# Earlier normalisations, fewer filler products and an earlier square in an eight-layer transformer kernel

**Profile.** The page is one execution under the profiler, slowest core; times in us unless marked ns, Lnnn a source line. Parts: engine busy times, 40 slices in busy tenths (PEclk is TensorE's granted clock), DMA queues, the critical chain, the costliest instruction groups (busy, mean ns, idle before and its releaser), DMA issues.

```text
span 499.2 us, 11517 instructions; the slowest of 8 cores (496.2 to 499.2 us)
## 1 busy us (share of the span) xinstructions
PE 453.1 (91%) x4746; PEld 278.1 (56%) x4746; DVE 322.8 (65%) x812; ACT 222.4 (45%) x406; POOL 168.7 (34%) x233
## 2 busy tenths in 40 slices
PE   7899988899899989999988998799979997999797
PEld 3466553567446664666635663366753643667545
DVE  6876474785664475765547957789564258895642
ACT  4765322564431205554336523566733235667241
POOL 5682101910100010001010004889721138887331
PEclk9999999999999999999989999999997999999989
DMA  5848100001000000000100000000000000000001
GB/s 125 185 91 256 43 24 5 3 7 27 12 2 0 1 0 1 1 3 11 26 8 1 1 3 0 1 1 3 3 3 0 1 0 1 1 3 3 3 0 43
DMA packets 12056, 11.30 MB, mean 23 GB/s; under 512 B 6066, under 2 KB 9060, under 8 KB 12004
## 3 DMA queue, kind: packets, MB, share of 16 engines
q1 hardware_dynamic: 12004, 10.56, 8.4%
HBM read 8.45 MB, written 0.52 MB: 18 GB/s over the span
## 4 chain that ended last, share of the span: by engine, by line
PE 56%; DVE 29%; ACT 9%; issue 3%; POOL 1%; DMA 1%; SPq 0%; DVEq 0%; POOLq 0%
PE bank_o L745 5%; PE bank_s L717 5%; PE bank_s L732 5%; DVE keys L1649 3%; DVE floored L1654 3%; DVE keys L1642 3%; DVE row_max L823 3%; PE bank_j L362 3%; DVE probs L825 3%; PE bank_o L1121 3%; ACT probs L1554 2%; PE bank_s L1108 2%; PE bank_s L1102 2%; PE bank_s L312 2%; PE bank_o L1719 2%
## 5 line engine op out<-in xcount | busy, mean ns | idle before, releaser
L409 POOL TENSOR_TENSOR root<-var,minus_half 128x4 f32<-128x4 f32 x16 | 16.4, 1028 | 187.9 <-DVE var L385 187.9
L823 DVE TENSOR_REDUCE row_max<-bank_s 128x16 f32<-128x1024 f32 x32 | 39.2, 1223 | 31.6 <-PE bank_s L717 31.4
L793 ACT ACTIVATE probs_t<-bank_s 128x512 f32<-128x512 f32 x64 | 34.7, 595 | 28.6 <-PE bank_s L732 28.6
L1607 POOL TENSOR_TENSOR keys<-keys 128x1024 f32<-128x1024 f32 x16 | 37.9, 2367 | 22.7 <-DVE keys L1649 22.7
L802 ACT ACTIVATE probs<-probs 128x1024 f32<-128x1024 f32 x32 | 33.8, 1057 | 23.1 <-DVE probs L825 23.0
L732 PEld LDWEIGHTS bank_s<-ident,probs 128*128 128x128 f32 x256 | 27.7, 141 | 25.2 <-ACT probs L802 23.6
L320 PE MATMUL bank_o<-idle_operand 128*128 128x512 bf16 x149 | 40.0, 397 | 0.0
L825 DVE TENSOR_TENSOR probs<-bank_s,row_max 128x1024 f32<-128x1024 f32 x32 | 39.2, 1224 | 1.1
L732 PE MATMUL bank_s<-ident,probs 128*128 128x128 f32 x256 | 34.7, 279 | 3.1 <-ACT probs L802 3.0
L745 PE MATMUL bank_o<-values,probs_t 128*64 128x18 f32 x1024 | 35.6, 212 | 0.0
L717 PE MATMUL bank_s<-keys,q_t 64*64 64x512 f32 x256 | 34.4, 596 | 1.3 <-ACT probs_t L793 0.7
(11 more groups left out here) (316 smaller groups left out, 1014.0 us busy)
## 6 DMA issues: line engine op xcount, KB each, us to landing
w<-in_moe SPq DMA_DIRECT2D x3, 512.0 KB, 7.6
w_qkv<-in_wqkv SPq DMA_DIRECT2D x2, 768.0 KB, 7.5
keys<-k_t SPq DMA_DIRECT2D x64, 16.0 KB
w_up<-in_up SPq DMA_DIRECT2D x2, 341.0 KB, 6.4
x<-in_x_in SPq DMA_DIRECT2D x2, 256.0 KB, 4.4
ctx<-in_ctx_t SPq DMA_DIRECT2D x2, 256.0 KB, 4.7
mask<-in_mask_l SPq DMA_DIRECT2D x8, 64.0 KB, 6.7
w_lo<-in_lo SPq DMA_DIRECT2D x2, 256.0 KB, 7.9
```

The costliest lines, as they stand in the source:

```text
L793: act.activation(st.probs_t[:, c * PAIRS // 2:(c + 1) * PAIRS // 2, :], turned_4[:, c, :, :], ACT.Copy).then_inc(pt_ready.sem, 1)
L823: dve.tensor_reduce(st.row_max[:, :], scores_3, AX, ALU.max).then_inc(max_ready.sem, 1)
L1607: pool.tensor_tensor(a, a, crossed_qk, ALU.add).then_inc(rotated.sem, 1)
```

**Starting point.**

- time, median of 3 runs: 502.88 us (502.83 to 502.98)
- the profiled execution's own time: 501.0 us
- its span on the slowest core (core 3): 499.2 us
- TensorE busy: 453.1 us (91%)
- VectorE busy: 322.8 us (65%)
- ScalarE busy: 222.4 us (45%)
- GpSimd busy: 168.7 us (34%)
- mean granted TensorE clock, core 3: 0.983
- the chain that ended last, by engine: PE 56%, DVE 29%, ACT 9%, issue 3%

**Task.**

```python
x = x + L0_xattn(layernorm(x), ctx, ...); x = x + L0_ffn(layernorm(x), ...)   # low-rank experts
x = x + L1_xattn(layernorm(x), ctx, ...); x = x + L1_ffn(layernorm(x), ...)   # mixture of 16 experts
x = x + L2_xattn(layernorm(x), ctx, ...); x = x + L2_ffn(layernorm(x), ...)   # channel mix
x = x + L3_xattn(layernorm(x), ctx, ...); x = x + L3_ffn(layernorm(x), ...)   # two local layers
```

```python
h = shift_token(x)
q, k, v = split(h @ wqkv)
q, k = l2norm(q) * qs, l2norm(k) * ksc
q, k = rotary_xpos(q, k)
x = x + local_attention(q, k, v) @ wo
h = (layernorm(shift_token(x)) * lg + lb) @ w1 + b1
a, g = split(h)
x = x + (a * gelu(g)) @ w2 + b2
```

**Change tried.** The statistics and the scaling of the normalisations ahead of the L1 and L3 attentions become one step of VectorE, with a stride of 4 steps in place of 9, and those attentions start without a lead. Filler products are taken out: most of those in these two normalisations, those ahead of the first transposes of the L1 and L3 attentions in stream 0, those of the gated MLP, and most of those at the start of the local attentions. The gated MLP issues the gate product of the next chunk right behind the up product of this one. In the local attentions the square of the first two tiles goes ahead of the rotation: ScalarE squares as soon as the projection is there, and VectorE's rotation of these tiles waits for the square. ScalarE's GELU table and its exponential table are loaded ahead of the wait for the transposes. The normalisation inside the local layers has a stride of 8 steps in place of 9.

```diff
--- before.py
+++ after.py
@@ -330,7 +330,7 @@
-        def layer_norm(st, rows, to, shift=False, layer=None, query=None, stride=AFTER, idle=(0, 0)):
+        def layer_norm(st, rows, to, shift=False, layer=None, query=None, stride=AFTER, idle=(0, 0), joined=False):
             moved = counting(st, "moved", 1 if shift else 0)
@@ -383,7 +383,8 @@
                     dve.bn_aggr(st.mean_var[:, u, :], parts).then_inc(gathered.sem, 1)
                 dve.wait_ge(gathered.sem, gathered.at(GT))
                 dve.tensor_scalar(st.var_eps[:, :], st.mean_var[:, :, 1], LN_EPS, None, ALU.add).then_inc(gathered.sem, 1)
-                yield
+                if not joined:
+                    yield
                 dve.wait_ge(root_ready.sem, root_ready.at(1))
                 step = InSteps(dve, newton)
@@ -412,6 +413,8 @@
             def scalar(act):
                 yield
+                if layer is not None:
+                    use_table(act, TABLE_GELU)
                 act.wait_ge(xt_in_psum.sem, xt_in_psum.at(1))
                 src = st.bank_j[:, :]
                 if len(to.shape) == 3:
@@ -720,7 +723,7 @@
                     last.then_inc(scored.sem, 1)
                 def turn_probs(u):
-                    if u == 0 and name != "L0" and st.i == 0:
+                    if u == 0 and name == "L2" and st.i == 0:
                         keep_clock(pe, st.bank_o[:, :], 8)
                     if u == GT - 1 and st.i == 1:
                         pe.wait_ge(added.sem, added.at(u - 1))
@@ -1444,12 +1447,21 @@
             def by_half(t):
                 return t.rearrange("p i (h d) -> p i h d", d=LD)
+            FIRST = 2
+
+            def wait_read(pe, t):
+
+                if t < FIRST:
+                    pe.wait_ge(products.sem, products.at(3 * (t + 1)))
+                else:
+                    pe.wait_ge(squared.sem, squared.at(t + 1))
+
             def tensor(pe):
                 def project_qk(t):
                     tokens = h_t[:, t * P:(t + 1) * P]
                     if t:
-                        pe.wait_ge(squared.sem, squared.at(t))
+                        wait_read(pe, t - 1)
                         if t >= 2:
                             pe.wait_ge(shifted.sem, shifted.at(t - 1))
                     pe.matmul(bank_ts[:, 0, :], tokens, w_qkv[l][:, 0:INNER], start=True, stop=True)
@@ -1475,7 +1487,7 @@
                     pe.wait_ge(unit.sem, unit.at(t + 1))
                     if t + 1 < GT:
-                        pe.wait_ge(squared.sem, squared.at(t + 2))
+                        wait_read(pe, t + 1)
                     for c in range(2):
                         for i in range(2):
                             for r in range(LPAIRS // 2):
@@ -1534,25 +1546,36 @@
                                              weights[:, r, :], start=r == 0, stop=r == LPAIRS - 1)
                     last.then_inc(y_ready.sem, 1)
-                keep_clock(pe, bank_ts[:, 0, :], (13, 3)[st.i])
+                keep_clock(pe, bank_ts[:, 0, :], 13 if l == 0 and st.i == 0 else 0)
                 pe.wait_ge(added_before.sem, added_before.at(0))
                 for u in range(GT):
                     last = pe.transpose(bank_p[:, u * P:(u + 1) * P], st.y[:, u, :], ident[:, :])
                 last.then_inc(xt_in_psum.sem, 1)
                 yield from pause(ROUND // 2)
                 wait_loaded(pe, f"local{l}")
-                keep_clock(pe, bank_v[:, :], 4)
+                keep_clock(pe, bank_v[:, :], 4 if l == 0 or st.i == 1 else 0)
                 pe.wait_ge(xt_ready.sem, xt_ready.at(2))
                 pe.wait_ge(copied_16, 4)
                 yield from in_rounds((0, project_qk), (15, project_v), (25, turn_qk), (28, scores), (37, turn_probs), (42, weigh_values), (45, project_o))
             def scalar(act):
                 def square_qk(t):
-                    act.wait_ge(products.sem, products.at(3 * (t + 1)))
+                    if t < FIRST:
+                        act.wait_ge(qk_in_psum.sem, qk_in_psum.at(t + 1))
+                    else:
+                        act.wait_ge(products.sem, products.at(3 * (t + 1)))
                     if t:
                         act.wait_ge(norms.sem, norms.at(2 * t))
                     act.activation(square.rearrange("p (i h) d -> p i (h d)", i=2), bank_ts[:, :, :], ACT.Square)\
                        .then_inc(squared.sem, 1)
+
+                def square_first(t):
+                    if t < FIRST:
+                        square_qk(t)
+
+                def square_later(t):
+                    if t >= FIRST:
+                        square_qk(t)
                 def copy_v(t):
                     act.wait_ge(v_in_psum.sem, v_in_psum.at(t + 1))
@@ -1591,6 +1614,8 @@
                         act.wait_ge(unit.sem, unit.at(t))
                     act.activation(st.l_root[:, :], st.l_log[:, :], ACT.Exp, scale=-0.5).then_inc(l_root.sem, 1)
+                if st.i == 0:
+                    use_table(act, TABLE_EXP)
                 act.wait_ge(xt_in_psum.sem, xt_in_psum.at(1))
                 act.wait_ge(st.edges, 2)
                 act.activation(h_t[0:half, :], bank_p[0:half, :], ACT.Copy).then_inc(xt_ready.sem, 1)
@@ -1598,7 +1623,7 @@
                 src = bank_p[half:P, :].rearrange("p (b t) -> p b t", t=S)
                 act.activation(by_seq[:, :, 1:S], src[:, :, 0:S - 1], ACT.Copy).then_inc(xt_ready.sem, 1)
                 yield from pause(ROUND // 2)
-                yield from in_rounds((4, square_qk), (11, inverse_roots), (15, copy_v), (25, copy_turned_qk), (30, exponential), (37, copy_turned_probs), (42, copy_weighed))
+                yield from in_rounds((0, square_first), (4, square_later), (11, inverse_roots), (15, copy_v), (25, copy_turned_qk), (30, exponential), (37, copy_turned_probs), (42, copy_weighed))
             def gpsimd(pool):
                 def add_crossed(t):
@@ -1635,7 +1660,10 @@
                     return pair[:, :, m, lo:lo + width].unsqueeze(2).broadcast_to([P, 2, LHEADS, width])
                 def rotate(t):
-                    dve.wait_ge(qk_in_psum.sem, qk_in_psum.at(t + 1))
+                    if t < FIRST:
+                        dve.wait_ge(squared.sem, squared.at(t + 1))
+                    else:
+                        dve.wait_ge(qk_in_psum.sem, qk_in_psum.at(t + 1))
                     if t >= 2:
                         dve.wait_ge(qk_turned.sem, qk_turned.at(2 * (t - 1)))
                     a = rotated_qk[t % 2].rearrange("p (i h d) -> p i h d", i=2, d=LD)
@@ -1702,16 +1730,25 @@
             def tensor(pe):
                 pe.wait_ge(xt_ready.sem, xt_ready.at(0))
                 wait_loaded(pe, f"mlp{l}")
-                for c, (at, m) in enumerate(HC):
+                def gate(c):
+                    at, m = HC[c]
                     if c >= 2:
                         pe.wait_ge(gelu_done.sem, gelu_done.at(c - 1))
                     pe.matmul(bank_g[c % 2][0:m, :], w_up1[l][:, HID + at:HID + at + m], st.x_t[:, :],
                               start=True, stop=True).then_inc(g_in_psum.sem, 1)
+
+                def up(c):
+                    at, m = HC[c]
                     if c:
-                        keep_clock(pe, st.bank_o[:, :], 3 if c == 1 and st.i == 0 else 0)
                         pe.wait_ge(gated.sem, gated.at(c))
                     pe.matmul(bank_a[0:m, :], w_up1[l][:, at:at + m], st.x_t[:, :],
                               start=True, stop=True).then_inc(a_in_psum.sem, 1)
+
+                gate(0)
+                for c in range(NC):
+                    up(c)
+                    if c + 1 < NC:
+                        gate(c + 1)
                     yield
                 for c, (at, m) in enumerate(HC):
                     pe.wait_ge(gated.sem, gated.at(c + 1))
@@ -1917,8 +1954,8 @@
             todo.append(prepare_keys(st, "L1"))
             todo.append(layer_norm(st, st.x, st.x_t[:, :], stride=ROUND // 2, idle=(5, 2)))
             todo.append(low_rank_experts(st, low_rank.made))
-            todo.append(layer_norm(st, st.x, st.x_t[:, :], query="L1", idle=(9, 3)))
-            todo.append(cross_attention(st, "L1", scale, mask=masks["L1"], bias_made=low_rank.made))
+            todo.append(layer_norm(st, st.x, st.x_t[:, :], query="L1", stride=ROUND // 4, idle=(1, 1), joined=True))
+            todo.append(cross_attention(st, "L1", scale, mask=masks["L1"], lead=0, bias_made=low_rank.made))
             todo.append(prepare_keys(st, "L2", project=False))
             todo.append(layer_norm(st, st.x, st.x_t[:, :], idle=(7, 2)))
             todo.append(mixture(st, mix_routing))
@@ -1927,12 +1964,12 @@
             todo.append(prepare_keys(st, "L3"))
             todo.append(layer_norm(st, st.x, st.padded[:, :, 1:S + 1], idle=(5, 2)))
             todo.append(channel_mix(st, mix.made))
-            todo.append(layer_norm(st, st.x, st.x_t[:, :], query="L3", idle=(14, 3)))
```

(5 more changed lines are left out.)

**Outcome.** Change in run time: -3.0%.

The changed kernel takes 487.46 us (median of 8 runs, 486.70 to 488.49) against 502.86 us before (median of 8 runs): a ratio of 0.970, with a 95% interval of 0.9687 to 0.9714, so 15.4 us less. The profiled execution took 486.7 us in place of 501.0 us.

What follows compares the result with a forecast made beforehand. Bounds: VectorE's fixed order at L1 and L3, TensorE at the second local layer's start, GpSimd in the first local tiles. The terms 3 + 3 + 3 + 1.3 + 1.4 + 0.3 = 12 us gave 490.9 us; range 486 to 498 us.

Steps and rivals of the forecast that it cites:

- The L1 attention: Ahead of the L1 attention, stream 0's scaling follows its root at once: at most 3.1 us there, 3 us expected.
- The L3 attention: At the L3 attention, VectorE has the same order as at L1, so the same 3 us was taken.
- The fillers ahead of the second local layer: At the second local layer's start TensorE is the path: 13 fillers take 2.81 us, four more about 0.9; about 3 go.
- The table load: In the last layer's chain, the 1.28 us load moves behind a wait: 1.3 us gained.
- The early square: In the local attentions' first tiles, GpSimd sets the pace, so squaring ahead gains only about 0.7 us a layer, 1.4 in both.
- The gates: In the gated MLP, gate products one chunk ahead gain 0.3 us, as TensorE is busy throughout there.
- The way to the other side: With fewer fillers TensorE falls to the lower clock, giving back 12 us and some 2 more: 505 us; slower's chance 0.08.

**Why the prediction of 491 us was near, and which of its terms were wrong.**

The prediction had the kernel faster by 12 us, mostly through work that leaves VectorE's and TensorE's path. It became 15.4 us faster. No single part did it; the time went where waits and fillers left the path, in several places: by stretches on cores at the full clock, the early square brought 4.0 us, the fillers of the local attentions 3.7 us, the earlier normalisation (joined step, shorter stride, no lead, fewer fillers, put back together) at L1 3.2 us and that at L3 1.25 us, and the gates, the stride and what is left in the MLPs 2.1 us, 14.2 us in all.

- **The L1 attention, predicted 3 us: 3.2 us.** Before, VectorE held stream 0's Newton step back until stream 1's statistics were through. With the step joined, the first row maximum after them came at 81.94 us in place of 86.77 us, for stream 1 at 86.62 in place of 89.17 us, and with the old normalisations back in the changed kernel the 3.2 us came back. The prediction's bound for the wait alone was 3.1 us, and it held the fillers to be mostly in idle time: three of them took 0.65 us of the chain there before. How much of the 3.2 us is theirs is not shown.
- **The L3 attention, taken as the same 3 us: 1.25 us.** This term failed. The same order doesn't give the same price, for two reasons. Stream 0's scaling now stands in front of stream 1's last work on VectorE: that pushed stream 1's residual add back by 1.52 us at L3, but by 0.64 us at L1. And GpSimd's add of the output bias (1.26 us) fell into stream 1's scaling, so that one piece took 1349 ns in place of some 342 ns. With that add held until the first row maximum, the pieces took 344 ns, the stretch became 0.95 us shorter and the kernel took 485.61 us. The two together, 0.88 us more push (read from the traces; no run undid it alone) and 0.95 us, are 1.8 of the 1.94 us by which L3 stayed behind L1. The Trainium skill, "SBUF — State Buffer", section "Who interferes with whom", has it that VectorE and GpSimd share a port pair as an exclusive lock, and that a `tensor_scalar` can take it; the trace agrees, since the scaling is a `tensor_scalar` and was held until the add ended.
- **The fillers ahead of the second local layer, predicted 3 us: 3.7 us.** The prediction's own rows, 2.81 and 0.9 us, add up to 3.7 us; the sum took 3 us without a reason. With them put back the changed kernel took 490.57 us, with 2.67 us in the MLP's stretch and 1.04 us in the next. The mechanism was right: TensorE was the path, and its 13 fillers stood in front of stream 1's last product.
- **The table load, predicted 1.3 us: nothing in the MLPs.** This step failed. The load of 1.28 us did lie in the chain of the kernel before, where stream 0's GELU started 0.95 us behind the end of its gate product. But stream 0 now enters the MLP ahead of stream 1, and its GELU waits 1.27 us for the gate product, which covers a load of 1.28 us. With the loads of both tables back at their first use both MLPs kept their length within 0.05 us. The Trainium skill, "ScalarE: Activation LUTs", section "What ACT_TABLE_LOAD costs", gives 1283 ns for the load; the trace agrees with 1.28 us. A duration that stands in the chain is worth only what no other wait of the new order covers. The other load, that of the exponential table, had no term in the sum and was worth 0.7 us: with it back, GpSimd started 1.04 us later in the second local attention, and the attention took 0.7 us more on all cores.
- **The early square, predicted 1.4 us in both layers: 4.0 us.** This step failed by size, and its reason was wrong. It held that GpSimd, busy without a break, sets the pace of the first tiles. GpSimd was busy (a tile every 5.37 us), but VectorE never idled for its adds. VectorE waited for ScalarE's square, 1.09 us for a tile, six times in the run. With the square put back alone the kernel took 491.89 us, and exactly the two stretches with the first four tiles grew, by 2.0 us each. GpSimd fell behind there and caught up in the idle time that it had later in the attention: 2.2 to 2.3 us in five waits with the square behind, 0.2 to 0.3 us in one wait with the square ahead. So GpSimd was not the limit before, and nearly is one now, as the 0.7 us of the exponential table show.
- **The gates, predicted 0.3 us: 0.7 us in the first MLP**, by the run with the gates put back; for the last MLP it is open. The stride of 8 in the local layers' normalisation, which the sum left out, brought 0.5 us in the first MLP and at most 0.1 us in the last, as far as a core with a lower clock tells. In the last MLP it put stream 1's Newton step beside two of GpSimd's adds, and two of its instructions took 1.4 us longer together; the section on the hardware has the lines.
- **The way to the other side**, TensorE falling to its lower clock with fewer fillers, did not come about as a whole: the cores' mean clock was 0.986 to 0.996 after and 0.983 to 0.996 before, and on the slowest core of either profiled execution the clock falls cost some 4.1 us. In the last MLP it did in part: where the clock fell, on six cores before and five after, this stretch went from between 25.05 and 25.26 us to between 25.50 and 25.99 us, though at the full clock it went from 24.90 to 24.27 us.

So that the sum came within 3.4 us was partly luck: two terms that were too high (L3 and the table, 3.05 us) were outweighed by terms that were too low: the square (2.6 us), the MLPs (1.8 us) and the fillers (0.7 us).

**What to carry to other kernels.**

An engine that is busy without a break isn't the limit if nobody on the path waits for it: look for who idles in front of each instruction of the chain, and how often. But its idle time later on bounds what a faster neighbour can gain: here the gain of 2.0 us a layer used up nearly all of the 2.3 us that GpSimd had idled. When a piece of work is moved ahead in an engine's fixed order, price what it now stands in front of, and what other engine it will run beside. Fillers that keep a clock up cost their full length wherever the stream behind them has work ready.

**What the runs showed of the hardware.**

One VectorE scaling of 128x128 float32 out of SBUF took 1349 ns beside a GpSimd add of 1.26 us, and 344 ns when the add was moved: the scaling seems to wait the add out, since its delay (1.0 us) is most of the add's length. In the last layer of the kernel after the same happens twice to the Newton step of stream 1:

```profile
462.36 1.27 POOL L1778 TENSOR_TENSOR y<-y,b_dn 128x512 f32<-128x512 f32 x1
...
463.04 0.61 DVE L391 SCALAR_TENSOR_TENSOR step<-root 128x4 f32<-128x4 f32 x1
...
463.71 1.26 POOL L1782 TENSOR_TENSOR y<-y,x 128x512 f32<-128x512 f32 x1
463.88 1.11 DVE L394 SCALAR_TENSOR_TENSOR rstd<-step,root 128x4 f32<-128x4 f32 x1
```

These two instructions (lines 391 and 394) take 0.16 us where no add runs beside them, and here each ends within 0.03 us of the add's end. It is so on all eight cores; with the stride back at 9 the adds come after the Newton step and both take 0.16 us. No run moved these adds alone, so what they cost the kernel is not shown.

Clock falls came on some cores and not on others with the same program, and what they cost depends on the order they fall into. In the kernel after, the first MLP took 23.9 us on five cores at a clock of 1.00 and 25.6 us on three at 0.93, and the last MLP 24.3 us on three at 1.00 and 25.5 to 26.0 us on five at 0.93. In the kernel before, a mean of 0.93 made the last MLP longer by only 0.15 to 0.36 us. The view by windows of one of the three cores of the first MLP (us, then busy time of PE, PEld, DVE, ACT and POOL, then the granted clock, the DMA share and GB/s):

```profile
370.00:374.00 4.00, 2.63 (x9) 1.05 (x8) 2.70 (x11) 0.65 (x1) 0.37 (x1) 0.86 0.00 0
374.00:378.00 4.00, 4.00 (x8) 1.60 (x7) 0.75 (x1) 1.16 (x3) 0.00 (x0) 0.71 0.00 0
378.00:382.00 4.00, 4.00 (x13) 1.79 (x12) 2.25 (x3) 1.71 (x4) 1.27 (x1) 1.00 0.00 0
```

TensorE was busy for 2.63 of the 4 us in which the clock began to fall (0.86), and for all of the next 4 us (0.71), and got the full clock again after them. The Trainium skill, "TensorE: Matmul & The Clock Gate", section "What's actually happening", says that a gate passes half of the pulses when TensorE has been little busy, 1.2 in place of 2.4 GHz; the traces agree on the half: a pair of products took 1.71 us at the low level and 0.86 us at the full one.
